# Graph mixture of experts: degree matmuls without a branch, the aggregate's branch amid a tile, first large transfers held until the first tile

## What was changed

TensorE's degree matmuls on C lose their branch; those on R3 move into the slow path's own block, and VectorE adds their (otherwise zero) sum in two more operations. In each aggregate tile the branch moves from behind the first matmul to behind the twelfth (six row tiles, two halves each). SyncE turns no rows of C before the first tile of nodes, and then two after each of the first five. GpSimd's load of W32b waits for the first aggregate tile. The second and third bounds are spread one tile of layer 0 later, with the scales and halves that follow them, and two loads of stored products move from tile 18 to tile 22.

```diff
@@ SyncE
-            turn_count_rows(0)
-            turn_count_rows(1)
             for t in range(NT):
                 turn_nodes(t)
-                if t + 2 < NT:
-                    turn_count_rows(t + 2)
+                for s in range(2 * t, min(2 * t + 2, NT)):
+                    turn_count_rows(s)
...
-                if k == 18:
+                if k == 22:
                     sp.wait_ge(S["w1_lo"], 2)
                     load_r(3)
                     load_r(4)
@@ GpSimd
             pool.wait_ge(S["C_ready"], 1)
             pool.wait_ge(S["r_full"], KT)
+            pool.wait_ge(S["ring_full"], 1)
             load_b(0)
@@ ScalarE, layer 0
-                if k in (5, 18, 26):
-                    w1_high((5, 18, 26).index(k))
+                if k in (5, 19, 27):
+                    w1_high((5, 19, 27).index(k))
@@ VectorE
+            V.memset(deg_rest[:], 0.0)
...
+                # at the end of the slow path
+                dve.wait_ge(S["deg_rest_ps"], 1)
+                V.tensor_copy(deg_rest[:, 0:NT - 1], ps_z[0][:, 0:NT - 1]).then_inc(S["deg_rest"], 1)
...
             def inverse_degrees(rows, tiles, n):
-                deg = ps_z[0][rows, tiles]
+                deg = deg_rest[rows, tiles]
                 inv = inv_col[rows, tiles]
+                link(V.tensor_tensor(deg, ps_z[0][rows, tiles], deg, ALU.add))
...
-                if k in (4, 17, 25):
-                    w1_scales((4, 17, 25).index(k))
+                if k in (4, 18, 26):
+                    w1_scales((4, 18, 26).index(k))
...
-                    if k - m in (6, 19, 27):
-                        w1_low((6, 19, 27).index(k - m), m)
+                    if k - m in (6, 20, 28):
+                        w1_low((6, 20, 28).index(k - m), m)
@@ TensorE
+                # at the end of the slow path: the degree matmuls on R3, as below, on deg_rest_ps
...
-            with pe.If(need_slow == 0):
-                degrees([(C3, s) for s in range(NT)])
-            with pe.Else():
-                degrees([(M3, s) for M3 in (C3, R3) for s in range(NT)])
+            for t in range(NT):
+                r = ROWS[t]
+                for s in range(NT):
+                    mm = T.matmul(ps_z[0][0:r, t:t + 1], C3[0:ROWS[s], s, t * P:t * P + r],
+                                  ones16[0:ROWS[s], 0:1], start=(s == 0), stop=(s == NT - 1))
+            mm.then_inc(S["deg_ps"], 1)
...
-                part(0, 0, C3, True, False)
-                with pe.If(need_slow != 0):
-                    for s in range(NT):
-                        part(0, s, R3, False, False)
-                        part(1, s, R3, False, False)
-                part(1, 0, C3, False, False)
-                for s in range(1, NT):
-                    part(0, s, C3, False, False)
+                for s in range(NT):
+                    part(0, s, C3, s == 0, False)
                     mm = part(1, s, C3, False, s == NT - 1)
+                    if s == HALF:
+                        with pe.If(need_slow != 0):
+                            for q in range(NT):
+                                part(0, q, R3, False, False)
+                                part(1, q, R3, False, False)
                 mm.then_inc(S["ring_full"], 1)
...
-                if k in (5, 18, 26):
-                    spread_bound((5, 18, 26).index(k))
+                if k in (5, 19, 27):
+                    spread_bound((5, 19, 27).index(k))
```

More of the change, by code:

```diff
@@ L190, in sage_moe_kernel @@
         inv_col = sb("inv_col", [P, NT], F32)
+        deg_rest = sb("deg_rest", [P, NT], F32)
         below = sb("below", [P, 1], F32)
@@ L260, in sage_moe_kernel @@
                  "logits_ps C_first exp_done gates_done hot_ready counted added slow_hot "
-                 "slow_counted slow_read slow_evac C_ready deg_ps inv_ready ring_full "
+                 "slow_counted slow_read slow_evac C_ready deg_ps deg_rest_ps deg_rest inv_ready ring_full "
                  "agg0_hi agg0_lo w0max w0all w0scale wr_hi wr_lo r_full r_evac r0_stored r0_in hotB_ready edge_cols "
@@ L1176, in _ @@
                         dve.wait_ge(S["r0_stored"], 16 * NT)
+                dve.wait_ge(S["deg_rest_ps"], 1)
+                V.tensor_copy(deg_rest[:, 0:NT - 1], ps_z[0][:, 0:NT - 1]).then_inc(S["deg_rest"], 1)
+                V.tensor_copy(deg_rest[0:TAIL, NT - 1:NT], ps_z[0][0:TAIL, NT - 1:NT]).then_inc(S["deg_rest"], 1)
+                dve.wait_ge(S["deg_rest"], 2)
             V.memset(ones_row[:], 1.0)
@@ L1451, in _ @@
                     r_half(j)
+                pe.wait_ge(S["slow_read"], CREDIT + NWIN)
+                pe.wait_ge(S["r_evac"], KT)
+                for t in range(NT):
+                    r = ROWS[t]
+                    for s in range(NT):
+                        mm = T.matmul(ps_z[0][0:r, t:t + 1], R3[0:ROWS[s], s, t * P:t * P + r],
+                                      ones16[0:ROWS[s], 0:1], start=(s == 0), stop=(s == NT - 1))
+                mm.then_inc(S["deg_rest_ps"], 1)
+                pe.wait_ge(S["deg_rest"], 2)
             pe.wait_ge(S["C_ready"], 1)
@@ L1500, in part @@
                                     y[0:ROWS[s], k, s, :], start=start, stop=stop)
-                part(0, 0, C3, True, False)
-                with pe.If(need_slow != 0):
-                    for s in range(NT):
-                        part(0, s, R3, False, False)
-                        part(1, s, R3, False, False)
-                part(1, 0, C3, False, False)
-                for s in range(1, NT):
-                    part(0, s, C3, False, False)
-                    mm = part(1, s, C3, False, s == NT - 1)
+                for s in range(NT):
+                    part(0, s, C3, s == 0, False)
+                    mm = part(1, s, C3, False, s == NT - 1)
+                    if s == HALF:
[3 more added lines that the diff above has]
+                                part(1, q, R3, False, False)
                 mm.then_inc(S["ring_full"], 1)
```

## What the kernel has to compute

```python
h0 = relu(layernorm(x))
gates = softmax(h0 @ gate_W + gate_b);  top_v, top_i = top_k(gates, 2)
deg = segment_sum(ones, dst);  inv_deg = where(deg > 0, 1 / max(deg, 1), 0)
def sage_conv(h, W_l, b_l, W_r):
    aggr = segment_sum(h[src], dst) * inv_deg
    return aggr @ W_l + b_l + h @ W_r
for e in range(4):
    h = h0
    for l in range(2):
        h = relu(sage_conv(h, Wl[e, l], bl[e, l], Wr[e, l]))
    expert[e] = h
out = x + sum(top_v * expert[top_i])
```

## Where the time went without the edit

| what | us |
|---|---|
| median of 3 runs | 608.76 |
| runs | 607.52 to 608.78 |
| profiled execution, its own time | 606.73 |
| its span in the profile | 605.0 |
| TensorE matmul busy | 537.8 (89%) |
| VectorE busy | 340.4 (56%) |
| ScalarE busy | 252.0 (42%) |
| GpSimd busy | 127.6 (21%) |
| TensorE's share of the chain that ended last | 69% |
| mean granted TensorE clock | 0.978 |

### One profiled run, no edit

How to read it: one execution, slowest core, us unless ns; L and a number is a source line. 1 busy time by engine, 2 the same in 40 slices (tenths; PEclk the granted TensorE clock), 3 DMA queues, 4 the chain that set the end, 5 groups by cost and what they waited for, 6 DMA issues and landing times.

```text
span 605.0 us, 9214 instructions
## 1 busy us (share of the span) xinstructions
PE 537.8 (89%) x2801; PEld 261.3 (43%) x2801; DVE 340.4 (56%) x890; ACT 252.0 (42%) x505; POOL 127.6 (21%) x129
## 2 busy tenths in 40 slices
PE   2459888988999669999989999899999999999991
PEld 2334444544544424444444444344444444444440
DVE  7786998999999616356899867012311101111010
ACT  5749896999999013114433422023111111111110
POOL 2010000100000003750020010434344342433311
PEclk9999998999999879999999999999999999999996
DMA  8835340415121567989964986999999999999941
GB/s 261 264 90 186 115 139 2 139 42 202 64 74 54 134 112 118 154 212 342 358 230 155 317 286 168 173 207 169 176 197 177 170 168 196 179 166 182 170 76 18
DMA packets 138270, 100.47 MB, mean 166 GB/s; under 512 B 112776, under 2 KB 112776, under 8 KB 138144
## 3 DMA queue, kind: packets, MB, share of 16 engines
q1 hardware_dynamic: 125136, 59.89, 45.0%
q0 software_dynamic: 13072, 39.75, 24.3%
HBM read 47.30 MB, written 27.33 MB: 123 GB/s over the span
## 4 chain that ended last, share of the span: by engine, by line
PE 69%; DVE 16%; issue 4%; DMA 4%; ACT 3%; DVEq 1%; POOL 0%; SPq 0%; POOLq 0%
PE ps_a L1591 19%; PE ring L1583 14%; PE ps_z L1416 8%; PE ring L1499 7%; PE ring L1397 5%; PE ring L1545 5%; PE ps_a L1416 4%; PE ps_a L1545 3%; DVE hotA L1106 2%; DVE wmx L1029 2%; DMA W32b<-in_L_gnn_Wr_dram 2%; ACT W L695 1%; DVE W L1049 1%; DVEq L1117 1%; DVE wmx_half L969 1%
## 5 line engine op out<-in xcount | busy, mean ns | idle before, releaser
L1340 DVE SCALAR_TENSOR_TENSOR ahl<-ring,tab,ahl 128x512 f16<-128x512 f32 x23 | 17.3, 750 | 143.4 <-ACT ahl L800 143.4
L718 ACT ACTIVATE zt<-iota,nslo_c 125x128 f16<-125x128 f16 x288 | 90.2, 386 | 11.5 <-PE ring L1397 7.4
L1416 PE MATMUL ps_z<-Wr,hT 128*128 128x512 f16 (+1 forms) x312 | 76.2, 384 | 6.0 <-DVE h L1013 6.0
L1583 PE MATMUL ring<-h,csel 128*128 x360 | 81.0, 379 | 0.0
L1106 DVE TENSOR_SCALAR hotA<-iota,col_c 125x100 f16<-125x100 f16 (+7 forms) x320 | 70.8, 292 | 0.6 <-issue 0.6
L1591 PE MATMUL ps_a<-W,agT 128*128 x276 | 63.3, 379 | 1.6 <-DMA agT<-ahl 1.6
L800 ACT ACTIVATE ahl<-ring,tab 128x512 f16<-128x512 f32 x23 | 15.8, 687 | 114.6 <-PE ring L1583 109.1
L1591 PE MATMUL ps_a<-W,hsel 128*128 x276 | 63.2, 379 | 0.0
L619 POOL DMA_INDIRECT out_dram<-tb,tab x23 | 37.3, 1621 | 116.0 <-ACT tb L786 101.3
L1545 PE MATMUL ring<-W0ab,aT 128*128 128x512 f16 (+1 forms) x264 | 58.1, 379 | 0.0
L1397 PE MATMUL ring<-hotA,hotB 125*128 125x100 f16 (+7 forms) x320 | 49.3, 284 | 6.0 <-DVE hotA L1106 3.0
(11 more groups left out here) (235 smaller groups left out, 637.4 us busy)
## 6 DMA issues: line engine op xcount, KB each, us to landing
W<-in_L_gnn_Wl_dram POOLq DMA_DIRECT2D x10, 1024.0 KB, 6.6
H_dram<-h SPq DMA_DIRECT2D x36, 256.0 KB
W<-in_L_gnn_Wr_dram POOLq DMA_DIRECT2D x6, 1024.0 KB, 8.9
R_dram<-Rout SPq DMA_DIRECT2D x18, 256.0 KB, 2.0
C<-C SPq DMA_DIRECT2D x1, 2925.0 KB, 12.6
CT_dram<-cts SPq DMA_DIRECT2D x1, 2880.0 KB
out_dram<-in_x_dram SPq DMA_DIRECT2D x1, 2500.0 KB, 9.7
xs<-in_x_dram SPq DMA_DIRECT2D x4, 512.0 KB, 5.3
```

The costliest lines, as they stand in the source:

```text
L718: nc.scalar.activation(absB[:, g % 2, c, :], iota16[0:EP, 0:P], ACT.Abs, bias=nslo_c[:, c, g:g + 1]).then_inc(S["absB_ready"], 1)
L1340: V.scalar_tensor_tensor(out=ahl[:, 1, :], in0=ring[i % 2][:], scalar=inv_of[:, i:i + 1], in1=ahl[:, 0, :], op0=ALU.mult, op1=ALU.subtract ...
L1416: mm = T.matmul(ps_r[r % 3][0:ROWS[t], :], hT[:, b, f, t * P:t * P + ROWS[t]], Wr16[:, e % 2, a, f, :], start=(f == 0 and n == 0), stop=(f ...
L1583: mm = T.matmul(total[:], columns[0:ROWS[s], s, :], hrow(s, b), start=False, stop=(s == NT - 1 and b == 1))
```

## Forecast, written ahead of the run

TensorE was taken to set the end where the change acts. 7.7 us from the two idle stretches plus 1.3 from the bounds, less 0.6 for crowding, made 8.4 us off 608.8: 600.4 us, range 596.8 to 605.2.

## Timing with the edit

Change in run time: -1.5%.

The kernel after takes 599.3 us (median, 598.5 to 601.2) against 608.3 us for the kernel before: a ratio of 0.9848, 95% interval 0.9819 to 0.9877, 9.0 us less by the medians. The profiled execution took 599.19 us, its span is 597.5 us, TensorE is busy for 536.8 us of it (90%), and its mean granted clock is 0.984. Timed again on another chip, the same kernel took 598.6 us against 609.55 us there (0.9812, 0.9779 to 0.9845). The ratios and their intervals are estimated from the fast runs and need not equal the quotient of the medians; one run of 617.4 us, of a kernel shown further down (transfers not held), was in the chip's slower state and is left out.

The account below looks back on a forecast made before the run.

Parts of the forecast that it names:

- the hole of 7.02 us goes, as its jump was fetched late behind the transfers: Behind the degree matmuls: TensorE's 7.02 us idle, read as a jump's fetch queued behind full DMA engines, was to go.
- half of the 1.40 us amid the degree matmuls goes: Amid the degree matmuls: about half of TensorE's 1.40 us idle was to go, 7.7 us together with the long hole.
- tile 0 keeps about 6 us, because the clock has already fallen: Aggregate tile 0: still about 6 us, the clock having fallen before the long hole (0.66, then 0.50).
- the later bounds save 1.3 us: Layer 0: bounds spread a tile later should save about 1.3 of the 2.2 us that TensorE waits for them.
- 0.6 us lost as the held-back transfers crowd into the aggregate: Aggregate: 0.6 us subtracted from the gain for the held-back loads and turns, which now crowd into it.
- VectorE's two added operations are hidden: VectorE's added pair of operations was to be hidden, with no time put down for it.
- The strongest way to a slower end: Tiles 0 and 1: load and turns released together delay the next jumps, 7.0 us come back, 611.2 us; slower 0.09.

## Looking back

### Why the prediction was right, and where its terms were not

The forecast was 600.4 us, 8.4 us less; measured were 599.3 us against 608.3, 9.0 us less (ratio 0.9848, 0.9819 to 0.9877). The mechanism of the largest term was right; three of the smaller terms were off, and that their errors nearly cancel is luck.

**The main cause.** Most of the gain is the jump behind the degree matmuls. Before, the taken path of the degree code ended with a jump over its untaken half (200 matmuls), and TensorE then stood for 7.02 us with nothing awaited (the hole), while the DMA engines were full. The record of the branch itself shows it: 8.13 us (the first 1.2 us pass while matmuls still run). The two ingredients were taken away one at a time: with the jump gone and the transfers started as early as ever, the hole is 0 and the kernel takes 601.4 us against 609.65; with the jump kept and the DMA engines idle, the branch takes 3.85 us, the hole is 2.74 us and the kernel takes 604.7 us. So the jump by itself costs 2.74 us, and the traffic stretched that by 4.28 us (7.02 - 2.74); without a jump the traffic makes no hole. That the stretching is a fetch of instructions that comes late is seen in the instruction queue: its last block ahead of the hole's end started 1.0 us after the jump began with the DMA engines idle and 5.6 us after it with them full, and TensorE went on 2.9 and 2.5 us behind that block.

From the first degree matmul to the end of aggregate tile 0 the kernel went from 18.03 to 10.80 us, 7.2 us less; from the first degree matmul to the end of the span the profiled execution got shorter by 7.1 us (399.91 to 392.79), as the other parts nearly cancel, and by 8.1 us in the second profile of the kernel after (391.84).

The Trainium skill, page "Runtime: NRT & Kernel Launch", section "Instruction fetch mechanics", says that instructions are fetched ahead in sequence in blocks of 16 KiB by a DMA queue of their own, and that a taken branch out of the fetched window waits for a fetch. The trace agrees: the instruction queue's packets are 0.02 MB each, one moves ahead of each resumption, 2.9 us ahead with the DMA engines idle, and the far jump takes 3.85 us where the ten short jumps over 20 matmuls take 0.20 to 0.33 us each.

**Step: the hole of 7.02 us goes, as its jump was fetched late behind the transfers.** Right, with the reason. But the forecast let three edits share in it: the branch taken out, the transfers held, and the tile branch moved behind twelve matmuls. Only the removed branch is needed, as the kernel with that edit alone has no hole. Putting the early transfers back into the kernel after gave 0.9828 of the kernel before, and putting the tile branch back behind its first matmul gave 0.9819, beside 0.9812 for the kernel after on the same chip, no difference that can be measured. Held transfers help only while the jump is there: alone they brought the kernel to 604.7 us (0.9929).

**Step: half of the 1.40 us amid the degree matmuls goes.** Wrong. The gap was 1.51 us in the kernel after, and 0.99 to 2.09 us in all kernels, with and without the degree branch, with and without early transfers, so neither makes it. In all eight profiles a block of the instruction queue starts 2.2 to 3.0 us before the gap ends, as at the end of the hole. That it is a fetch behind the jump out of the counting code, over the slow path, would fit this and its place; no run tried it, and the cause stays open.

**Step: tile 0 keeps about 6 us, because the clock has already fallen.** Right: 5.83 us, 6.39 us in the second profile (5.68 to 7.00 us over all), with the granted clock at 0.50 from 206 us on and at full again within the tile. The 7 us of idle time were not what lowered it: with the hole and without it, the clock falls during the degree matmuls, behind TensorE's wait of 2.3 to 2.4 us for the counting's end (in the kernel before it was at 0.50 from 208 us on, ahead of the hole at 210.01 us).

**Step: the later bounds save 1.3 us** (the bounds of the second and third expert's weights are spread one tile of layer 0 later). Right in kind, too small in size. With the bounds put back where they were, and all else as in the kernel after, layer 0's neighbour products take 110.98 us against 107.67 and 107.84 us, 3.2 us more, and the kernel 601.85 us (0.9895, 0.9856 to 0.9933). TensorE waits 2.2 us for them again. All four timings with the later bounds lie at 0.981 to 0.985 of the kernel before, the two without them but with the branch removed at 0.987 and 0.990, some 3 to 5 us higher. Neighbouring intervals overlap, and the timings compared come from different chips, each against the kernel before on its own, so the sign is better founded than the size.

**Step: 0.6 us lost as the held-back transfers crowd into the aggregate.** Wrong: the aggregate lost nothing (38.90 us for its nine tiles in every kernel). A loss of about 2.2 us stands elsewhere, for which the forecast had no term. With the bounds as before, layer 0's products went from 108.77 to 110.98 us: TensorE's wait for the maximum of the second set of weights loaded into the buffer W32b rose from 0.7 to 2.9 us, as that load took 12.1 us where it had taken 9.9. Holding the transfers is not what does it: the kernel with only the branch removed has the same loss (a wait of 2.8 us, a load of 12.0 us, 111.39 us of products), and the kernel with held transfers and the jump still there has not (0.5, 9.7 and 108.53 us). It goes with the earlier TensorE: the counts' store and the loads of stored products behind it do not come forward by as much, so they run nearer to W32b's load. Over the eight profiles, the distance from those loads to W32b's and the time of W32b's go mostly together: 10.3 and 9.5 us ahead, the load takes 9.9 and 9.7 us; 9.0 us ahead, 10.5 us; 7.3 to 8.2 us ahead, 11.4 to 12.1 us. But the kernel with only the branch removed breaks the row (9.1 us ahead, 12.0 us), and no run set this overlap alone, so it is argued, not shown.

The kernel after with its transfers not held is the one with 10.5 us: its layer 0 products take 106.78 us, about 1 us less than in the kernel after (107.67 and 107.84). So holding the transfers may cost about 1 us by now; with one profile and no difference in the times, this is open.

**Step: VectorE's two added operations are hidden.** Right: the inverse degrees are ready at 213.1 us, tile 0 ends at 215.5 us.

**The strongest way to a slower end** was that the released transfers stop the short jumps of the next tiles, 611.2 us. It did not happen: the nine tiles behind tile 0 take 38.90 us in every kernel, with the DMA share at 1.06 during them in the kernel after. Here the short jumps cost nothing even under full traffic; only the far one did.

So the sum came out by errors that offset: the bounds were worth about 1.9 us more than put down, the loss in layer 0 took about 1.6 us more than the crowding was given, and 0.7 us of the small gap was not gained. With the measured terms it is 7.0 + 3.2 - 2.2 = 8.0 us, against 8.4 foretold, 7.1 and 8.1 us in the two profiles, and 9.0 us by the medians; what the medians have beyond the profiles is not explained.

### What to carry to other kernels

Where an engine stands idle with nothing awaited right behind a conditional, look for a jump over a large untaken body, and make the common path straight: move the rare work into a block that is already rare and combine the results with one cheap operation. It matters most where the jump coincides with the release of large transfers; if the jump must stay, holding the transfers back for some microseconds bought back 4.28 of its 7.02 us here. When TensorE gets several microseconds earlier, look at the DMA chain behind it for what does not come forward with it, and move the small steps that wait on its loads.

### What the runs showed of the hardware

- A jump of TensorE's program over 200 matmuls took 3.85 us with the DMA engines idle and 8.13 us with them full, of which 2.74 and 7.02 us were idle time of TensorE. A jump over 20 matmuls took 0.20 to 0.33 us in the kernels before and after, and behind the first matmul of a tile or behind the twelfth it cost nothing that shows at 216 ns a matmul, in nine tiles of every kernel.
- The jump out of the counting code took 3.3 to 3.8 us in every kernel, too, and cost no idle time of its own, since TensorE had to wait longer for VectorE there (3.50 us before, from 200.5 us on; the degree matmuls began at 205.09 us).
- Matmuls ran without a gap with the DMA share at 1.09 (tile 0 in the kernel after with its transfers not held, 6.30 us); full traffic alone did not starve TensorE.
- GpSimd stood still for 10.6 to 12.1 us between its second W32b issue and the next three small operations, wherever that load was placed (10.81 us before, 11.40 us after); the traces name nothing that it waited for. After the change this reached VectorE, which waited 4.65 us for the row numbers while building the routing tables; the aggregate kept its pace all the same (38.90 us for nine tiles).
